# The top output of a chunk: eight Relus with accumulators on ScalarE, or one Relu there and a reduction on VectorE

**Trace summary.** The page is one execution under the profiler, slowest core; times in us unless marked ns, Lnnn a source line. Parts: engine busy times, 40 slices in busy tenths (PEclk is TensorE's granted clock), DMA queues, the critical chain, the costliest instruction groups (busy, mean ns, idle before and its releaser), DMA issues.

```text
span 276.7 us, 3357 instructions; the slowest of 8 cores (270.8 to 276.7 us)
## 1 busy us (share of the span) xinstructions
PE 252.5 (91%) x902; PEld 172.3 (62%) x902; DVE 226.6 (82%) x210; ACT 231.3 (84%) x496; POOL 225.1 (81%) x105
## 2 busy tenths in 40 slices
PE   6277839989999998999999999999999999999994
PEld 2123436757676766868577767677676767686672
DVE  0438708998987989999997998988999998899770
ACT  2449169798998899899989898999999898997970
POOL 1223337999899898989999989899789989997991
PEclk9565989999999999999999999999999999999999
DMA  7999999979794978959996969788887949301000
GB/s 157 223 241 202 208 267 234 237 174 235 177 246 114 233 163 171 215 109 237 220 226 164 227 129 235 164 204 200 181 213 156 217 114 233 89 0 30 18 0 9
DMA packets 18292, 47.57 MB, mean 172 GB/s; under 512 B 3200, under 2 KB 3424, under 8 KB 18272
## 3 DMA queue, kind: packets, MB, share of 16 engines
q1 hardware_dynamic: 18272, 47.35, 74.8%
HBM read 40.29 MB, written 0.10 MB: 146 GB/s over the span
## 4 chain that ended last, share of the span: by engine, by line
PE 37%; ACT 29%; issue 12%; DVE 10%; DMA 7%; SPq 2%; POOL 1%; ACTq 1%; DVEq 0%
PE y L417 17%; ACT zh L475 15%; PE y L407 11%; PE y L428 9%; DVE z L691 7%; ACT top L527 4%; DMA x_row<-x_rows 4%; ACT direct L507 3%; DMA raw_w1b<-w1b 3%; ACT hidden L498 3%; ACT hidden_ps L494 2%; DVE zl L280 1%; ACT row_ps L543 1%; DVE z_ps L691 1%; POOL zl L280 1%
## 5 line engine op out<-in xcount | busy, mean ns | idle before, releaser
L280 POOL TENSOR_TENSOR zl<-z,zh 128x1024 fp32r<-128x1024 f32 x89 | 210.7, 2400 | 23.7 <-ACT zh L475 23.6
L475 ACT ACTIVATE zh<-z 128x1024 fp32r<-128x1024 f32 x89 | 94.9, 1073 | 9.8 <-DVE z L691 9.2
L417 PE MATMUL y<-zh,w2h 128*128 128x512 f32 x184 | 83.9, 456 | 9.5 <-ACT zh L475 9.5
L417 PE MATMUL y<-zh,w2l 128*128 128x512 f32 x184 | 72.6, 395 | 0.0
L407 PE MATMUL y<-z,raw_w 128*128 128x512 f32 x144 | 67.9, 594 | 0.0
L691 DVE TENSOR_TENSOR z<-swapped_ps,x_rot 128x1024 f32<-128x1024 f32 x57 | 67.1, 1215 | 0.5 <-PE y L407 0.5
L691 DVE TENSOR_TENSOR z<-hidden_ps,x_rot 128x1024 f32<-128x1024 f32 x53 | 62.5, 1215 | 0.0
L280 DVE TENSOR_TENSOR zl<-z_ps,zh 128x1024 fp32r<-128x1024 f32 x31 | 37.8, 1220 | 24.3 <-ACT zh L475 24.1
L428 PE MATMUL y<-zl,w2h 128*128 128x512 f32 x184 | 55.8, 401 | 0.0
L417 PEld LDWEIGHTS y<-zh,w2h 128*128 128x128 f32 x184 | 34.8, 189 | 27.2 <-issue 12.0
L417 PEld LDWEIGHTS y<-zh,w2l 128*128 128x128 f32 x184 | 34.9, 190 | 12.2 <-issue 6.0
(11 more groups left out here) (37 smaller groups left out, 180.7 us busy)
## 6 DMA issues: line engine op xcount, KB each, us to landing
x_rot<-x_rots SPq DMA_DIRECT2D x64, 512.0 KB, 8.2
x_row<-x_rows SPq DMA_DIRECT2D x16, 256.0 KB, 10.1
swapped<-hidden SPq DMA_DIRECT2D x32, 64.0 KB, 2.1
swapped<-hidden SPq DMA_DIRECT2D x16, 128.0 KB, 2.4
sq_parts<-sq_high SPq DMA_DIRECT2D x28, 64.0 KB, 5.2
raw_w<-w SPq DMA_DIRECT2D x4, 256.0 KB, 13.0
sq_parts<-sq_low SPq DMA_DIRECT2D x14, 64.0 KB, 5.4
x_sq<-x_own SPq DMA_DIRECT2D x3, 256.0 KB, 6.1
```

The lines of the kernel that those rows point to most:

```text
L280: eng.tensor_tensor(zl[:, slot(step), :], from_z, zh[:, slot(step), :].bitcast(F32), ALU.subtract).then_inc(s_low[step.kind], 1)
L417: mm = pe.matmul(y, w[:, step.k * PAIR + j, :], zh[:, slot(step), j * C:(j + 1) * C], start=step.first() and j == 0 and w is wh, stop=Fals ...
L475: act.activation(zh[:, slot(step), :], from_z, ACT.Copy).then_inc(s_high, 1)
```

**Old kernel.**

- time, median of 3 runs: 278.44 us (276.54 to 278.84)
- time of the profiled execution: 278.47 us
- its span, slowest core: 276.7 us
- PE busy: 252.5 us, 91%
- ACT busy: 231.3 us, 84%
- DVE busy: 226.6 us, 82%
- POOL busy: 225.1 us, 81%

**Task.**

```python
for i, (w, b) in enumerate(zip(weights, biases)):   # x: (1024, 32, 64); w0, w1: 128 rows
    z = einsum('bhd,bfd->bhfd', hidden, x).reshape(B, H * F, D)
    y = relu(einsum('bcd,oc->bod', z, w) + b[None, :, None])
    if i == 0:
        hidden, direct = y[:, :64, :], y[:, 64:, :]
    else:
        direct = y
    finals.append(direct)
return concatenate(finals, axis=1).sum(-1)
```

**Change tried.** The eight Relus of 64 columns with accumulators become one Relu of 512 columns without one, after step 8 of the round. A tensor_reduce on DVE sums it over d, after step 2 of the round that follows. PE waits for the Relu's semaphore in place of the accumulators'. The last chunk was already done in this way.

```diff
-RELU_TOP_AT = (8, 9)
+RELU_TOP_AT, SUM_TOP_AT = 8, 2
...
-            sp.wait_ge(s_sum_top, CORE_BATCH)
+            sp.wait_ge(s_sum_top, NCHUNK)
...
-                    pe.wait_ge(s_sum_top, BPC * (step.chunk - Y2BUF + 1))
+                    pe.wait_ge(s_top, step.chunk - Y2BUF + 1)
...
-            def relu_top(chunk, half):
-
-                if half == 0:
-                    summed(2, chunk)
-                for b in range(half * BPC // 2, (half + 1) * BPC // 2):
-                    cols, n = slice(b * DIM, (b + 1) * DIM), chunk * BPC + b
-                    act.activation(top[:, cols], y2[:, chunk % Y2BUF, cols], ACT.Relu, bias=biases[:, 1:2],
-                                   accum_out=sum_top[:, n:n + 1]).then_inc(s_sum_top, 1)
-
-            def relu_last_top(chunk):
+            def relu_top(chunk):
 
                 summed(2, chunk)
 
-                act.wait_ge(s_sum_top, BPC * chunk)
+                wait(act, s_sum_top, chunk)
                 act.activation(top[:, :], y2[:, chunk % Y2BUF, :], ACT.Relu, bias=biases[:, 1:2])\
                    .then_inc(s_top, 1)
...
-                for half in range(2):
-                    if step.at == RELU_TOP_AT[half] and step.round:
-                        relu_top(step.round - 1, half)
+                if step.at == RELU_TOP_AT and step.round:
+                    relu_top(step.round - 1)
...
-            relu_last_top(NCHUNK - 1)
+            relu_top(NCHUNK - 1)
...
-            def sum_last_top(chunk):
-
-                dve.wait_ge(s_top, 1)
+            def sum_top_of(chunk):
+
+                dve.wait_ge(s_top, chunk + 1)
                 dve.tensor_reduce(sum_top[:, chunk * BPC:(chunk + 1) * BPC],
                                   top[:, :].rearrange("p (b d) -> p b d", d=DIM), AX_X, ALU.add)\
-                   .then_inc(s_sum_top, BPC)
+                   .then_inc(s_sum_top, 1)
...
+                if step.at == SUM_TOP_AT and step.round > 1:
+                    sum_top_of(step.round - 2)
...
-            sum_last_top(NCHUNK - 1)
+            sum_top_of(NCHUNK - 2)
+            sum_top_of(NCHUNK - 1)
```

**Outcome.** The edit cost 0.55% of the run time.

The kernel after the change takes 279.44 us (median of 20 runs) where the kernel before takes 277.88 us in the same sessions: a ratio of 1.0055, with a 95% interval of 1.0036 to 1.0075. It is slower by about 1.5 us, within 1% but beyond the uncertainty. The forecast was 1.6 us the other way, and its range ended at 279.4 us.

What follows compares the result with a forecast made beforehand. The prediction took TensorE to bound the kernel between 60 and 250 us, with some 4.1 us of its idle time recoverable. Somewhat under half back gave 278.4 - 1.6 = 276.8 us, range 274.3 to 279.4 us.

Steps and rivals of the forecast that it cites:

- TensorE bounds the middle, and only its idle time can come back: Between 60 and 250 us TensorE is busy 187.44 of 190 us, so relieving ScalarE can recover only TensorE's idle time.
- The single Relu saves about 1.9 us of ScalarE a chunk; the reduction takes about 0.7 us of VectorE: Over 15 chunks, ScalarE gets back some 28 us and VectorE takes on some 10 us, 0.69 us a chunk.
- A faster ScalarE shortens TensorE's waits for zh: In rounds chained through hidden, direct and top Relus, ScalarE's relief shortens VectorE's waits and TensorE's 2.5 us for zh.
- somewhat under half of 4.1 us: Expected gain, 1.6 us, out of TensorE's idle time: 2.56 us in the middle, 0.83 before it and 0.69 after.
- VectorE has about 14 us of idle time, 11.9 of them waiting for zh, so 10 us more fit: Between 60 and 250 us, VectorE's idle time was set against the added reductions, 0.69 us a chunk.
- The rival: Reduction queued ahead of a product delays TensorE about 0.3 us in 15 rounds: 281.7 us; slower by over 1%: chance 0.11.

**Why the prediction was wrong.**

The main cause of the measured outcome: the new reduction of 128x512 on VectorE stands between two products of the hidden half (steps 2 to 5 of a round, which read `hidden_ps`). In some rounds VectorE and ScalarE wait for each other in a ring, and this stretch of VectorE's queue is part of it, so each turn grows by up to the 0.59 us for which the reduction holds VectorE. Without the reduction and with the single Relu kept, the twelve rounds from chunk 2 to chunk 14 took 181.8 us, as before the change; the change has 183.4. With the reduction moved from after step 2 to after step 6, behind the hidden half, they took 181.8 us again.

Point by point:

- *TensorE bounds the middle, and only its idle time can come back.* Right in the main: rounds that TensorE fills took 15.2 us before the change, after it, and with ScalarE relieved and no reduction. But the round of chunk 5, 15.75 us long before the change, is set by the ring and not by TensorE.
- *The single Relu saves about 1.9 us of ScalarE a chunk; the reduction takes about 0.7 us of VectorE.* Right in size: the Relu took 0.69 us in the trace after, and the reduction 0.67 us, of which 0.59 us reach the next instruction.
- *A faster ScalarE shortens TensorE's waits for zh, in the rounds where the chain runs through the hidden, direct and top Relus, and somewhat under half of 4.1 us comes back.* This step failed. With the single Relu and no reduction the twelve rounds took 181.8 us, the same as before, and TensorE's waits for zh were still 2.5 us. In the round of chunk 5 they come out of the ring of VectorE's products and ScalarE's hidden and direct Relus, and no top Relu stood in it: before the change these ran while ScalarE would otherwise have waited for VectorE. In the round of chunk 9 the top Relus did delay VectorE and TensorE; there the relief took 0.28 us off the step and TensorE's wait fell from 0.68 to 0.39 us, but the next round became 0.28 us longer, with ScalarE waiting 1.46 us for TensorE's last matmul. The prediction counted the top Relus into the chain from a list of waits, without following one turn in the order of time. What came back was 0.25 us at the end of the kernel.
- *VectorE has about 14 us of idle time, 11.9 of them waiting for zh, so 10 us more fit.* This failed too. The idle time was there (15.1 us by the busy shares, so the 14 was a little low), but not where the reduction was put: in the round of chunk 5 it is a wait of 1.75 us behind the swapped half's products, and the reduction stands ahead of three products of the hidden half. An idle total says nothing of an instruction that stands where the engine has none. The cost was 1.6 us over twelve rounds.
- *The rival, VectorE's added reduction delaying z, zh and TensorE by 0.3 us in each of 15 rounds.* Its mechanism is the one that won. Its size was off: against the same kernel without the reductions, two rounds took 0.59 us more, two took 0.27 to 0.30 us more, one took 0.20 us less and seven hid it, since the rounds differ in their kinds of step. So the price was 1.6 us and not 4.5.

The Trainium skill, page Perfetto Trace Analysis, section Optimization Strategy, says to find the gaps on the engine that matters, name what each one waits for, and make that start sooner or end sooner. By that, the trace agrees: the gap on TensorE (0.88 us before a matmul of zh at 163.81 us in the trace after, 0.68 us in the same place before) led to zh, from there to the hidden Relus and to VectorE's products, and with one instruction moved out of that path it is 0.38 us.

The same page, section Identifying the Most-Contended Engine, holds matmul busy time for a poor measure of how near TensorE is to its limit. The trace agrees: TensorE's modelled idle time grew by 1.1 us between 60 and 250 us, where the marks of the rounds show 1.6 us. The kernel before with the reduction added and the weights displaced by 32 bytes went further: with its slower matmuls it had TensorE idle for only 2.85 us, and its twelve rounds took 2.55 us more.

Left open: the ring was followed in order of time in the round of chunk 5 alone. That the reduction's place is the cause in those of chunks 6, 9 and 12 too is shown by the move, which gave their time back (16.07, 14.79 and 15.05 us); through which instructions it acts there, and why one round became shorter, wasn't taken apart.

**What to carry to other kernels.**

When a balanced kernel gets one more instruction on a busy engine, follow one turn of the steady state in time order, name the instructions of the ring that sets its length, and put the new one in the idle stretch outside it; here the same 0.59 us cost 1.6 us over twelve rounds at one place and nothing at another. Work taken off an engine pays only if it stood in the chain that sets the length, and then only until the next limit: here 28 us taken off ScalarE gave 0.0 us in the rounds and 0.25 us at the end. And time experiments of half a per cent by a mark that recurs each round, since it agrees within 0.2 us across cores where the whole span varied by 6 us.

**What the runs showed of the hardware that wasn't expected.**

Where the weights lie in SBUF changed the pace of the fp32r matmuls. With a buffer of 32 bytes a partition allocated ahead of them, a matmul of 512 columns took 395 ns in place of 391 in its record, and a round that TensorE fills 15.33 us in place of 15.19, some 0.14 us in each. The same buffer allocated last brought back both. The two runs were on different chips, but the chip isn't the cause: on the first one a second kernel with the displaced weights (each reduction done twice) also had 15.33 us and 396 ns, and two without it 15.2 us and 391 ns. One of these two had a second top buffer of 2048 bytes a partition ahead of the weights, so not every shift does it. The native fp32 matmuls stayed at 592 ns. What in the address matters wasn't taken apart; it is enough to upset a comparison of half a per cent, so a probe's own buffers belong behind all others.
